# Eight attention passes written out, expert tiles moved out of the last pass, and mixing, gate and residual placed inside it

**Profiler page.** The page is one execution under the profiler, slowest core; times in us unless marked ns, Lnnn a source line. Parts: engine busy times, 40 slices in busy tenths (PEclk is TensorE's granted clock), DMA queues, the critical chain, the costliest instruction groups (busy, mean ns, idle before and its releaser), DMA issues.

```text
span 2220.5 us, 38939 instructions
## 1 busy us (share of the span) xinstructions
PE 1946.7 (88%) x12104; PEld 1695.2 (76%) x12104; DVE 1400.0 (63%) x3505; ACT 985.6 (44%) x2005; POOL 678.7 (31%) x657
## 2 busy tenths in 40 slices
PE   6979797982489999999998998999899989999981
PEld 4758484851378988988897898889789978988871
DVE  6575666668566656655674665566466646656685
ACT  3323232321245555545554555455455545555541
POOL 1202020200753233225323322432432233243355
PEclk9979798985699999999999999999999999999995
DMA  7430302003532221132112213211121231112223
GB/s 275 149 114 0 114 0 79 35 28 123 201 110 71 62 81 52 42 102 83 46 32 62 61 41 89 88 44 42 49 64 41 83 96 51 40 54 65 79 75 115
DMA packets 124649, 168.72 MB, mean 76 GB/s; under 512 B 14464, under 2 KB 93072, under 8 KB 123920
## 3 DMA queue, kind: packets, MB, share of 16 engines
q1 hardware_dynamic: 111168, 132.39, 19.1%
q0 software_dynamic: 12448, 33.59, 4.5%
q10 hardware_dynamic: 816, 0.14, 0.0%
HBM read 101.05 MB, written 65.01 MB: 75 GB/s over the span
## 4 chain that ended last, share of the span: by engine, by line
PE 70%; issue 12%; DVE 7%; POOL 7%; ACT 2%; DMA 1%; DVEq 0%; POOLq 0%; SPq 0%; ACTq 0%
PE bank L945 15%; PE score_banks L892 15%; PE score_banks L931 6%; PE bank L957 4%; PE bank L974 4%; POOL scratch_slot_x L1344 3%; PE bank L931 3%; PE bank L979 2%; POOL rows L1378 2%; PE score_banks L741 2%; DVE ptl L1812 1%; PE bank L967 1%; PE score_banks L698 1%; DVE prob L1765 1%; PE bank L863 1%
## 5 line engine op out<-in xcount | busy, mean ns | idle before, releaser
L1812 DVE TENSOR_TENSOR ptl<-score_banks,pth 128x512 fp32r<-128x512 f32 (+3 forms) x432 | 257.9, 622 | 221.8 <-ACT pth L1211 221.2
L1193 ACT ACTIVATE prob<-prob,negmax 128x128 f32<-128x128 f32 (+15 forms) x256 | 307.8, 1202 | 132.3 <-DVE prob L1765 114.7
L945 PE MATMUL bank<-pth,vh 128*128 128x256 f32 x1088 | 321.8, 296 | 49.7 <-issue 27.3
L945 PE MATMUL bank<-pth,vl 128*128 128x256 f32 x1088 | 315.1, 290 | 0.0
L945 PE MATMUL bank<-ptl,vh 128*128 128x256 f32 x1088 | 314.9, 289 | 0.0
L1211 ACT ACTIVATE pth<-score_banks 128x512 fp32r<-128x512 f32 (+3 forms) x432 | 221.1, 544 | 148.1 <-PE score_banks L931 143.9
L892 PE MATMUL score_banks<-kh,qh 128*128 128x512 f32 (+3 forms) x640 | 274.7, 429 | 12.5 <-DVE ql L495 7.0
L1765 DVE TENSOR_SCALAR_CACHE_REDUCE prob<-score_banks,negmax 128x512 f32<-128x512 f32 (+3 forms) x384 | 249.0, 648 | 51.6 <-PE score_banks L894 17.4
L945 PEld LDWEIGHTS bank<-pth,vh 128*128 128x128 f32 x1088 | 212.5, 195 | 69.3 <-issue 62.6
L1765 DVE TENSOR_SCALAR_CACHE_REDUCE prob<-score_banks 128x512 f32<-128x512 f32 (+3 forms) x256 | 162.1, 633 | 120.1 <-PE score_banks L894 107.7
L1812 DVE TENSOR_TENSOR ptl<-bank,pth 128x512 fp32r<-128x512 f32 (+3 forms) x208 | 119.5, 575 | 187.0 <-ACT pth L1211 187.0
(11 more groups left out here) (321 smaller groups left out, 3941.3 us busy)
## 6 DMA issues: line engine op xcount, KB each, us to landing
w1T<-in_L_ffn_gate_up_proj SPq DMA_DIRECT2D x128, 192.0 KB, 2.5
scratch_slot_x<-zero SPq DMA_DIRECT2D x64, 256.0 KB, 2.1
xr<-scratch_slot_x SPq DMA_DIRECT2D x128, 128.0 KB, 2.7
scratch_slot_y<-ym POOLq DMA_DIRECT2D x128, 128.0 KB, 2.8
w2T<-in_L_ffn_down_proj SPq DMA_DIRECT2D x128, 96.0 KB, 2.5
scratch_khi<-khi SPq DMA_DIRECT2D x4, 1024.0 KB, 4.3
scratch_klo<-klo SPq DMA_DIRECT2D x4, 1024.0 KB, 7.4
scratch_vhi<-vhi SPq DMA_DIRECT2D x4, 1024.0 KB, 5.8
```

The source lines that it names most:

```text
L945: last = nc.tensor.matmul(ps[OB][:, 0:HPP * P], v[:, b, :], pt[:, b].rearrange("p i q -> p (i q)"), start=(b == 0 and x == 0), stop=(b == ...
L1193: nc.scalar.activation(row, row, ACT.Exp, bias=negmax[:, w % 2:w % 2 + 1], scale=-1.0, accum_out=rowsum[:, t % 4, i:i + 1]).then_inc(p_rea ...
L1812: V.tensor_tensor(ptl[:, at, i, :], turn_bank(w, g)[:, 0:n * P].rearrange("p (b q) -> p b q", q=P), pth[:, at, i, :].bitcast(F32), ALU.sub ...
```

**Timings so far.**

| what | value |
|---|---|
| time, median of 3 (lowest to highest) | 2211.92 us (2207.13 to 2220.72) |
| the profiled execution, its span | 2222.23 us, 2220.5 us |
| busy: TensorE, VectorE, ScalarE, GpSimd | 88%, 63%, 44%, 31% |
| last pass, 2000 to 2100 us: TensorE, VectorE, ScalarE, GpSimd busy | 97.45, 63.16, 53.64, 34.62 us |
| granted TensorE clock there; from 2150 us to the end | 1.00; 0.62 |
| last output projection (L957) starts | 2174.2 us |
| gathers (L1378), from 2150 us on | 40 recorded of 64, 1004 ns each |
| one mix: L1778 once, L1780 three times | 416 ns, 486 ns each |
| rotation of a query block on GpSimd, its first operation (L483, half the partitions) | 1268 ns, six operations in a rotation |
| tile store, issue to landing | 2.8 us |

**Reference program.**

```python
# second layer, x1 from the first; xn1 = _layernorm(x1)
def _L1_attn_ref(x, Wq, Wk, Wv, Wo):           # H = 16, KVH = 4, HD = 128
    ...
    scores = jnp.einsum('bkgqd,bksd->bkgqs', qg, k) * scale
    scores = scores + causal
    attn = jax.nn.softmax(scores, axis=-1)
    out = jnp.einsum('bkgqs,bksd->bkgqd', attn, v)
    ...
    return out @ Wo

def _L1_ffn_ref(hidden_states, gate_weight, gate_up_proj, down_proj):  # E = 64, I = 96
    ...
    top_v, top_i = jax.lax.top_k(router_probs, K_SKIP)                 # 4 of 64
    top_v = top_v / jnp.clip(top_v.sum(axis=-1, keepdims=True), 1e-12)
    def body(acc, expert):
        w1, w2, we = expert
        gate, up = jnp.split(x @ w1.T, 2, axis=-1)
        h = jax.nn.silu(gate) * up @ w2.T
        return (acc + h * we[:, None], None)
...
x = L0_attn_u
xn = _layernorm(x, axis=-1)
s = _L0_attn_ref(xn, L0_attn_in_proj_w, L0_attn_conv_w, L0_attn_conv_b, L0_attn_A_log, L0_attn_dt_bias, L0_attn_D_skip, L0_attn_norm_w, L0_attn_o_proj_w)
g = _silu(_L0_ffn_ref(xn, L0_ffn_wq_gate, L0_ffn_s_gate, L0_ffn_wq_up, L0_ffn_s_up, L0_ffn_wq_down, L0_ffn_s_down))
x = x + s * g
xn = _layernorm(x, axis=-1)
s = _L1_attn_ref(xn, L1_attn_Wq, L1_attn_Wk, L1_attn_Wv, L1_attn_Wo)
g = _silu(_L1_ffn_ref(xn, L1_ffn_gate_weight, L1_ffn_gate_up_proj, L1_ffn_down_proj))
x = x + s * g
return x
```

**Change tried.** The three shapes of pass stay, but all eight are emitted one after the other with constant semaphore values, with no loop. A table says how many expert tiles each row tile gets: 16 in the first pass, 18 in each middle one, 4 in the last. In the last pass GpSimd gathers between its rotations from row tile 4 on, VectorE mixes from row tile 6 on, in an order (`MIX`) set by when the memory that the result shares with `xn1T` is free. SiLU becomes `m * (tanh(m) + 1)` with halved mixing weights (tanh on ScalarE, the rest on VectorE). GpSimd multiplies by the attention sum and adds `x1` for 15 row tiles during row tiles 13 to 15; VectorE does the last one after the pass.

```diff
         FIRST, MIDDLE, LAST = "first", "middle", "last"
-        LATE = 7
-
-        def tiles_at(kind, t):
-
-            if kind == FIRST:
-                at = t - LATE
-                pairs_from = 2 * (NT - LATE) - TPP
-                if at < pairs_from:
-                    return [at] if at >= 0 else []
-                return [2 * at - pairs_from, 2 * at - pairs_from + 1]
-            if kind == LAST and t >= FEW:
-                return [2 * t - FEW, 2 * t - FEW + 1] if 2 * t - FEW < TPP else []
-            return [t]
-
-        for kind in (FIRST, MIDDLE, LAST):
-            assert sum((tiles_at(kind, t) for t in range(NT)), []) == list(range(TPP))
-
-        def tile_after(kind, t):
+
+        def kind_of(p):
+
+            return FIRST if p == 0 else LAST if p == NAP - 1 else MIDDLE
+
+        TILE_AT = [[0] * 7 + [1] * 2 + [2] * 7] + [[1] * 12 + [2] * 2 + [1] * 2 for _ in range(NAP - 2)] + [[1] * 4 + [0] * 12]
+        assert sum(map(sum, TILE_AT)) == NSLOT_TILES
+
+        def tiles_at(p, t):
+
+            first = sum(map(sum, TILE_AT[:p])) + sum(TILE_AT[p][:t])
+            return list(range(first, first + TILE_AT[p][t]))
+
+        def tile_after(p, t):
 
             if t + 1 < NT:
-                return tiles_at(kind, t + 1)[:1]
-            return [TPP] if kind != LAST else []
+                return tiles_at(p, t + 1)[:1]
+            return tiles_at(p + 1, 0)[:1] if p + 1 < NAP else []
+
+        MIX = [n for b in ((0, 1), (2,), (3,)) for k in range(KD) for c in b for n in (k * FEW + 2 * c, k * FEW + 2 * c + 1)]
+        MIX_FROM = [2 * 6 + 1, 2 * 7, 2 * 7 + 1, 2 * 8, 2 * 8 + 1, 2 * 9, 2 * 9 + 1, 2 * 10, 2 * 10 + 1, 2 * 11,
+                    2 * 12, 2 * 12 + 1, 2 * 13, 2 * 13 + 1, 2 * 13 + 1, 2 * 14]
+        GATHER_AT = {4: (0, 1), 5: (2,), 6: (3,), 7: (4, 5), 8: (6, 7), 9: (8, 9), 10: (10, 11), 11: (12, 13), 12: (14, 15)}
+        FINISH_AT = {13: MIX[0:4], 14: MIX[4:11], 15: MIX[12:14] + MIX[11:12] + MIX[14:15]}
+        assert sorted(MIX) == list(range(NT))
+        FINISH = sum(FINISH_AT.values(), [])
+        assert sorted(FINISH) == list(range(NT - 1))
 
...
-            def next_tiles(p, first, last):
-
-                for j in range(first, last):
-
-                    sp.wait_ge(moe_ready, (p * TPP + j) * 3 + 3)
+            def next_tile(n):
+
+                if n + RAW < NSLOT_TILES:
+                    sp.wait_ge(moe_ready, n * 3 + 3)
                     sp.sem_inc(sp_passed, 1)
-                    load_tile(p * TPP + j + RAW, j % RAW)
-
-            def during_pass(p):
-                next_tiles(p, 0, 2)
-
-                sp.wait_ge(wq_lo, p + 1)
-                sp.sem_inc(sp_passed, 1)
-                load_wq(p + 1)
-                next_tiles(p, 2, TPP - 2)
+                    load_tile(n + RAW, n % RAW)
 
             def next_keys(p, kv):
                 for c in range(NPASS):
@@ -638,29 +632,30 @@
             sp.wait_ge(scattered, 16 * NT * TOP)
             for j in range(RAW):
                 load_tile(j, j)
-            with sp.Fori(0, KVH - 1, 1) as kv:
-                for q in range(KVP):
-                    p = kv * KVP + q
-                    during_pass(p)
-                    if q == KVP - 1:
-                        next_keys(p, kv + 1)
-                    next_tiles(p, TPP - 2, TPP - 1)
-                    if q == KVP - 1:
-                        next_values(p, kv + 1, range(NPASS // 2))
-                    next_tiles(p, TPP - 1, TPP)
-                    if q == KVP - 1:
-                        next_values(p, kv + 1, range(NPASS // 2, NPASS))
-                    next_outputs(p)
-            for p in range(NAP - KVP, NAP - 1):
-                during_pass(p)
-                next_tiles(p, TPP - 2, TPP)
-                next_outputs(p)
-            next_tiles(NAP - 1, 0, TPP - RAW)
+            for p in range(NAP):
+                if p and p % KVP == 0:
+                    next_values(p - 1, p // KVP, range(NPASS // 2, NPASS))
+                for t in range(NT):
+                    if t == NT - 2 and p + 1 < NAP and (p + 1) % KVP == 0:
+                        next_keys(p, (p + 1) // KVP)
+                    for n in tiles_at(p, t):
+                        next_tile(n)
+                    if t == 0 and p:
+                        next_outputs(p - 1)
+                    if t == 1 and p + 1 < NAP:
+                        sp.wait_ge(wq_lo, p + 1)
+                        sp.sem_inc(sp_passed, 1)
+                        load_wq(p + 1)
+                    if t == NT - 1 and p + 1 < NAP and (p + 1) % KVP == 0:
+                        next_values(p, (p + 1) // KVP, range(NPASS // 2))
 
             sp.wait_ge(q_ready, query_no(NAP - 1, ("Q", HPP - 1, NPASS - 1)) + 1)
             sp.dma_start(x1a, scratch["x1"].rearrange("(n p) d -> p n d", p=P)).then_inc(x1_loaded, 16)
-            for n in range(NT):
-                sp.wait_ge(res_ready, n + 1)
+            for j, n in enumerate(FINISH + [NT - 1]):
+                if j < NT - 1:
+                    sp.wait_ge(res_ready, j + 1)
+                else:
+                    sp.wait_ge(last_ready, 1)
                 sp.dma_start(out[0, n * P:(n + 1) * P, :], x1a[:, n, :]).then_inc(out_stored, 16)
             sp.wait_ge(out_stored, 16 * NT)
...
-            attention_pass(0, FIRST)
-            with pe.Fori(0, NAP - 2, 1) as q:
-                attention_pass(q + 1, MIDDLE)
-            attention_pass(NAP - 1, LAST)
+            for p in range(NAP):
+                attention_pass(p, kind_of(p))
...
+                def tanh_after(w):
+                    for j in range(NT) if kind == LAST else []:
+                        if MIX_FROM[j] + 1 == w:
+                            if j < 2:
+                                act.wait_ge(moe_stored[j], 16 * NSLOT_TILES // 2)
+                            else:
+                                act.wait_ge(gate_ready, j - 1)
+                            act.wait_ge(mixed, j + 1)
+                            nc.scalar.activation(ym[:, j % 2, :], mo[:, MIX[j], :], ACT.Tanh).then_inc(th_ready, 1)
...
+                    tanh_after(w0)
...
+                    tanh_after(w1)
                 if kind == LAST:
                     outputs(NT - 1)
 
-            attention_pass(0, FIRST)
-            with act.Fori(0, NAP - 2, 1) as q:
-                attention_pass(q + 1, MIDDLE)
-            attention_pass(NAP - 1, LAST)
-
-            for n in range(NT):
-                act.wait_ge(mixed, n + 1)
-                nc.scalar.activation(mo[:, n, :], mo[:, n, :], ACT.Silu).then_inc(gate_ready, 1)
...
+                def gather(j):
+
+                    if j == 0:
+                        for x in range(2):
+                            pool.wait_ge(moe_stored[x], 16 * NSLOT_TILES // 2)
+                    if j >= GATHERS:
+                        pool.wait_ge(mixed, j - GATHERS + 1)
+                    for k in range(TOP):
+                        at = MIX[j] * TOP + k
+                        pool.indirect_dma_start(
+                            rows4[:, j % GATHERS, k, :], None, scratch["slot_y"][:, :],
+                            bass.IndirectOffsetOnAxis(slots[:, at:at + 1].bitcast(U32), 0)).then_inc(gathered[j % GATHERS], 16)
+
+                def finish(n):
+
+                    pool.wait_ge(x1_loaded, 16)
+                    pool.wait_ge(gate_ready, MIX.index(n) + 1)
+                    pool.wait_ge(s1_done, p * WPP + HPP * (n + 1) + AHEAD)
+                    nc.gpsimd.tensor_tensor(s1[:, n, :], s1[:, n, :], mo[:, n, :], ALU.mult).then_inc(final_chain, 1)
+                    pool.wait_ge(final_chain, FINISH.index(n) + 1)
+                    nc.gpsimd.tensor_tensor(x1a[:, n, :], x1a[:, n, :], s1[:, n, :], ALU.add).then_inc(res_ready, 1)
+
                 def store(n):
 
-                    pool.wait_ge(ym_ready, p * TPP + n + 1)
-                    pool.dma_start(scratch["slot_y"][bass.ds((p * TPP + n) * P, P), :], ym[:, n % 2, :]).then_inc(moe_stored[n % 2], 16)
+                    pool.wait_ge(ym_ready, n + 1)
+                    pool.dma_start(scratch["slot_y"][bass.ds(n * P, P), :], ym[:, n % 2, :]).then_inc(moe_stored[n % 2], 16)
 
                 for t in range(NT):
-                    tiles = tiles_at(kind, t)
+                    tiles = tiles_at(p, t)
                     if kind == FIRST and t == FEW:
 
                         pool.wait_ge(scattered, 16 * NT * TOP)
                     for n in tiles[:-1]:
                         store(n)
+                    if kind == LAST and queries_at(kind, t):
+                        asked = sum(len(GATHER_AT.get(x, ())) for x in range(t))
+                        for x in range(min(asked, GATHERS)):
+                            pool.wait_ge(gathered[x], 64 * ((asked - 1 - x) // GATHERS + 1))
                     for job in queries_at(kind, t) if not (kind == FIRST and t < FEW) else []:
                         rotate(pool, nc.gpsimd, query_no(p, job), job[1], job[2])
```

(118 more changed lines are left out.)

**After the run.** The edit saved 2.5% of the run time.

The changed kernel takes 2159.91 us (2158.14 to 2161.82, 4 runs) against 2216.32 us before (2207.13 to 2221.05, 4 runs): ratio 0.9751, 95% interval 0.9713 to 0.9789, so 56 us faster by the medians. The profiled execution took 2158.14 us, its span is 2156.3 us; VectorE is busy 65% of it and GpSimd 33%.

The account below looks back on a forecast made before the run. TensorE was taken to set the pace, busy 97% of a stretch in the attention passes. From 2212 us, minus 37 for back edges, minus 41 for the tail, plus 8 for last-pass costs, came 2142 us, range 2122 to 2170.

Parts of the forecast that it names:

- the two mechanisms: Removing the middle-pass loop's back edges gives back 37 us; moving the tail's work into the last pass gives 41 us.
- Back edges: Middle-pass loop: five edges written out give back 37 us, 27 of TensorE's waits and 10 of slower matmuls.
- The feared stalls in a long straight program: Middle passes: instruction stalls, with in-order waits on gathers in the last, cost some 110 us, 2245 us; slower over 1%: 0.02.
- Tail: After the last output projection: about 5 us instead of 46, as gathers and most finishing move inside the last pass; 41 us less.
- 8 us for the work moved into the last pass: Last pass: cost put down for VectorE's added work sometimes delaying TensorE and gathers pushing back query rotations; 8 us.
- had room for some 28 us more: Last pass: VectorE, 63% busy, takes 16 mixes and 16 gates, loses some 10 us of expert work; about 28 us more fit.
- expert tiles only move: Across the passes: expert tiles change place, so TensorE's sum of work is unchanged.
- the gathers' pushing back of the query rotations: Last pass, near row tiles 5 to 7: GpSimd's gathers (5 us a row tile) delay rotations (7.7 us each); within the 8 us.

**Why the prediction was right, with two of its terms too small.**

The forecast was 2142 us with a range of 2122 to 2170; the kernel took 2159.91. Direction, range and the two mechanisms held, and the gain was 56 us where 70 had been summed.

- **Main cause.** Three large terms make the outcome. The loop over the middle passes cost 45 us in stalls and slow clock at its five back edges, and the tail behind attention was 46.3 us and is now 4.7; against these, passes 1 to 7 together took 27 us more than with the loop alone written out (957.5 - 941.4 = 16.1 and 205.1 - 194.4 = 10.7), as the middle passes took in 12 expert tiles and the last one the gathers, mixes, gates and residuals. 45.4 + 41.6 - 26.8 = 60 us of the 64 us between the two traces (56 us between the medians), and the remainder lies mostly ahead of the first pass mark, where the code is the same. Most of the gain is the loop's: written out and nothing else changed, the kernel took 2169.79 us, and the whole change took it only some 10 us further, to 2159.91 us (ratio 0.9751 against 0.9797; their intervals just overlap).
- **Back edges: right, in all somewhat too small.** The prediction read 27.3 us of waits on issue and put 2 us an edge on the slower clock, 37 us in all. With the loops of the kernel before written out and nothing else changed it took 2169.79 us (ratio 0.9797, 0.9773 to 0.9822), and passes 1 to 5 lost 45.4 us, 9.1 an edge. Right at the edges the 37 us held: TensorE's output projections on either side of an edge came 20.45 to 21.00 us apart with the loop and 13.03 without, 38 us for the five, of which 27.3 were the waits and 11 the slower matmuls. What the prediction did not have is mostly a second stretch of slow matmuls some 10 us behind an edge (granted clock 0.66 from 1208 to 1213 us) behind three of the edges, which the written-out form does not show there; each cost 1.5 us. No run shows what brings it about.
- **Written-out code: no price seen.** The feared stalls in a long straight program did not come: no wait of TensorE on issue is left after 600 us. The Trainium skill, "Runtime: NRT & Kernel Launch", section "Instruction fetch mechanics", says that straight code is prefetched while "Branching breaks sequential prefetch". The trace agrees in its outcome (two waits of 2.5 to 3 us at each edge before, none after); no run here shows the fetch itself.
- **Tail: right.** The prediction said that what follows the last output projection would shrink: 46 us would become 5, and measured are 46.3 and 4.7: the last head additions, a multiply, an add and a store.
- **The step that failed: 8 us for the work moved into the last pass.** It reasoned that VectorE, 63% busy, had room for some 28 us more, and that expert tiles only move. Measured, the passes together took 27 us more than with the loop alone written out. The tiles are not to blame: the middle passes grew by 3.2 us each for two tiles, 16.1 us in passes 1 to 5, but with all gathers, mixes, gates and finishes put behind the pass the last pass took 164.9 us, 29.5 us less than with the loop alone written out, when it had 12 more tiles and eight of the 16 mixes in it. Nor was VectorE's load larger than reckoned: its busy time in the last pass rose from 129.4 to 152.6 us, by 23 us and not 28, as eight mixes had stood in that pass before. What was wrong is the price of that load. The last pass of the changed kernel took 205.1 us against those 164.9, so the work cost it 40 us, while VectorE was busy 42.6 us longer (152.6 against 110.0 us). TensorE paid for it twice: it idled 26.4 us longer, and it ran the same matmuls 12.6 us slower at a granted clock of 0.93 instead of 1.00.
- **Why spare time on VectorE did not help.** Its instructions run in program order, and TensorE waits for `ptl` and `prob` from it in every row tile. A mix of 3.5 us stood ahead of one `ptl`, and TensorE waited 2.88 us for it; one of 5.0 us stood ahead of a `prob`, and TensorE waited 4.53 us. With the gates and all but the first operation of each mix narrowed to one column on VectorE, the last pass fell by 10.5 us and the kernel took 2149.75 us.
- **A cost that the prediction did not have: VectorE slowed by GpSimd.** The mixes were costed at 1.9 us from the tail of the kernel before, where GpSimd only gathered. Beside GpSimd's multiply and add a mixing operation took 0.9 us instead of 0.49. With these GpSimd operations one column wide the mixes there were back at three in 1.52 us (from 2.64), the last pass fell by 7.4 us and the kernel took 2152.54 us. Both narrowings together took 18.1 us off the pass and gave 2139.46 us, so the two costs add. Beside the rotations of the queries, whose GpSimd operations last 1.3 us, it was worse: two mixes took 1.2 us for each operation (3.55 and 3.63 us for three), and slow mixes beside the rotations stayed with the finish narrowed (up to 2.79 us for three operations). The Trainium skill, "SBUF — State Buffer", section "SBUF: two separate sides", says that VectorE and GpSimd share one pair of ports under an exclusive lock, which a VectorE operation with two inputs in SBUF needs while GpSimd reads there; the slowed three-operand mixes agree with it.
- **Late rotations: no gain from removing the wait.** The prediction named the gathers' pushing back of the query rotations as a part of its 8 us. TensorE did wait 4.0 us for one. With the gathers put behind the rotations that wait went, but the waits on VectorE, whose mixes had moved too, grew by 6.6 us, and the kernel took 2160.38 us, no less than with them.

What stays open: of the 40 us, 18 are shown to come from the mixing, gate and finish operations' width. The other 22 are not divided. With both narrowings in, VectorE is still busy 132.1 us in that pass, 22.1 more than with nothing added, which matches in size but shows no cause; no run took these short operations, the gathers and the tanh away one by one, nor moved the mixes out from beside the rotations. What an expert tile costs in the last pass was not measured apart from the mixes there either.

**What to carry to other kernels.**

Work moved from a serial tail into a stretch bound by another engine is not free because its own engine has idle time: count what stands, in program order, ahead of the results that the bounding engine waits for, and cost it at the speed it has beside the work that runs there, with the clock that the new idle gaps take from TensorE. Here 41.6 us of tail were bought with 27 us more in the passes, so the placing brought some 10 us by the medians, while the written-out loop brought most of the rest. Two things could be tried from here, and were not: mixes placed where GpSimd only gathers, and fewer of them ahead of a result that TensorE waits for. Where a loop's back edge shows waits on issue, look at the granted clock behind the edge too, and measure the written-out form by itself.

**What the runs showed of the hardware that was not expected.**

- A back edge of the hardware loop cost 7.6 us right at the edge (38 us for five), of which 5.5 us were waits on issue and the rest slower matmuls at a granted clock down to 0.51; with a second stretch of slow matmuls in some passes it was 9.1 us a pass.
- VectorE operations of 128x256 with both tensors in SBUF, the on-chip memory, took 0.49 us beside GpSimd's gathers, about 0.9 us beside its 128x256 tensor operations and 1.2 us beside the rotations' operations of 1.3 us. Even the one with a single tensor input went from 0.35 to 0.82 and 1.39 us.
- An operation one column wide is far from free: the 48 narrowed mixing operations had a median of 220 ns, against 485 ns at full width, and a mean of 437 ns, or 306 ns with GpSimd's finish narrowed too.
